# Reordered preparation ahead of eight attention heads, with earlier weight products, output bias and query row

**Profiler page.** One profiled execution on the slowest core, in us unless ns is written; L12 is line 12 of the kernel. 1 busy time (PEld: TensorE's weight loads), 2 busy tenths in 40 slices (PEclk: granted clock), 3 DMA queues, 4 the chain that ended last, 5 costly groups with the idle time before them and its releaser, 6 DMA issues.

```text
span 222.3 us, 3680 instructions; the slowest of 8 cores (219.8 to 222.3 us)
## 1 busy us (share of the span) xinstructions
PE 212.2 (95%) x1523; PEld 196.4 (88%) x1523; DVE 160.4 (72%) x294; ACT 69.8 (31%) x141; POOL 7.0 (3%) x15
## 2 busy tenths in 40 slices
PE   8399999999999999999999999999999999999990
PEld 8398999999999999999999999999887878886760
DVE  0721797999989999999474485766562479995464
ACT  2021654034041040040040040000395978843331
POOL 0400000000010000000000000002030000000000
PEclk9855699999999999999999999999999999999998
DMA  5999005911200202020000000000000000000002
GB/s 120 322 321 327 12 6 133 362 60 77 93 4 0 94 3 94 3 94 0 3 1 0 3 0 3 0 0 3 0 3 0 0 0 0 3 0 0 0 1 94
DMA packets 2976, 12.45 MB, mean 56 GB/s; under 512 B 336, under 2 KB 400, under 8 KB 2320
## 3 DMA queue, kind: packets, MB, share of 16 engines
q1 hardware_dynamic: 2592, 11.40, 15.2%
q10 hardware_dynamic: 368, 0.82, 1.4%
HBM read 11.67 MB, written 0.56 MB: 55 GB/s over the span
## 4 chain that ended last, share of the span: by engine, by line
PE 92%; DMA 4%; ACT 2%; DVE 1%; issue 0%; ACTq 0%; DVEq 0%
PE banks L419 51%; PE banks L468 10%; PE banks L363 6%; PE banks L522 6%; PE banks L504 5%; DMA ring<-in_fc_t 4%; PE banks L371 2%; PE banks L492 2%; PE banks L328 2%; PE banks L438 2%; PE banks L353 1%; PE banks L338 1%; ACT values L596 1%; PE banks L345 1%; PE banks L396 1%; PE banks L443 1%
## 5 line engine op out<-in xcount | busy, mean ns | idle before, releaser
L419 PE MATMUL banks<-values,ring 128*128 128x129 f32 x1024 | 116.1, 275 | 0.0
L419 PEld LDWEIGHTS banks<-values,ring 128*128 128x128 f32 x1024 | 115.1, 192 | 0.2 <-issue 0.2
L795 DVE SCALAR_TENSOR_TENSOR ring<-r_row,p_col,adj_t 128x1024 f32<-128x1024 f32 (+2 forms) x80 | 81.5, 1066 | 16.6 <-PE banks L419 15.6
L555 ACT ACTIVATE values<-v_col 128x8 f32<-128x8 f32 x8 | 1.7, 218 | 81.3 <-PE banks L363 81.3
L814 DVE SCALAR_TENSOR_TENSOR y<-banks,rden,y 128x128 f32<-128x128 f32 x64 | 17.5, 344 | 0.4
L596 ACT ACTIVATE values<-banks,v_col 128x128 f32<-128x128 f32 x64 | 17.3, 380 | 0.0
L363 PE MATMUL banks<-w_val,h_t 128*128 128x128 f32 x128 | 15.6, 275 | 0.0
L363 PEld LDWEIGHTS banks<-w_val,h_t 128*128 128x128 f32 x128 | 14.9, 192 | 0.0
L468 PE MATMUL banks<-conv_hi 128*128 128x512 f32 x34 | 13.8, 405 | 0.0
L468 PE MATMUL banks<-conv_hi,conv_lo 128*128 128x512 f32 x34 | 13.4, 394 | 0.0
L468 PE MATMUL banks<-conv_lo,conv_hi 128*128 128x512 f32 x30 | 11.8, 395 | 0.0
(11 more groups left out here) (145 smaller groups left out, 207.3 us busy)
## 6 DMA issues: line engine op xcount, KB each, us to landing
adj_t<-in_adj_t SPq DMA_DIRECT2D x4, 1024.0 KB, 15.5
r_row<-r_rows SPq DMA_DIRECT2D x7, 512.0 KB, 3.6
layer<-in_raw SPq DMA_DIRECT2D x1, 1472.0 KB, 11.4
ring<-in_fc_t ACTq DMA_DIRECT2D x1, 512.0 KB, 8.5
ring<-in_fp SPq DMA_DIRECT2D x1, 512.0 KB, 9.2
out_t<-ring SPq DMA_DIRECT2D x2, 256.0 KB, 2.0
late<-in_late SPq DMA_DIRECT2D x1, 368.0 KB, 11.7
vecs<-in_vecs SPq DMA_DIRECT2D x1, 336.0 KB, 7.9
```

The lines of the kernel that those rows point to most:

```text
L419: last = pe.matmul(o_block(j, i), block(scores, first + i), values[h % 2][:, t, :], start=(t == 0 and i % 3 == 0), stop=(t == T - 1), skip ...
L555: return act.activation(dst, src, ACT.Copy)
L795: dve.scalar_tensor_tensor(out=ring[:, tile_slot(j, t), cols], in0=r_row[h % R_ROWS][:, cols], scalar=p_col[:, t, h:h + 1], in1=adj_t[:, t ...
```

**Starting point.**

| what | before |
|---|---|
| time, median of 3 runs (lowest) | 224.01 us (223.99) |
| span of the profiled execution, slowest core | 222.3 us |
| span over the cores | 219.8 to 222.3 us |
| busy TensorE / VectorE / ScalarE | 212.2 / 160.4 / 69.8 us |
| chain that ended last, TensorE's share | 92% |
| of that, attention matmuls (L419) | 51% of the span |
| mean granted TensorE clock, slowest core | 0.958 |

**Computes.**

```python
h = jnp.maximum(_layernorm(x, axis=-1), 0.0)
feat_proj = (feats @ fc_w + fc_b).reshape(bs, n, HEADS, dim).transpose(0, 2, 1, 3)   # feats = h
q = feat_proj @ q_w + q_b
k = feat_proj @ k_w + k_b
masked = q + jnp.swapaxes(k, -1, -2) + (1.0 - adj_mat[:, None]) * NEG
attn = jax.nn.softmax(jax.nn.leaky_relu(masked, negative_slope=0.01), axis=-1)
out = (attn @ feat_proj).transpose(0, 2, 1, 3).reshape(bs, n, HEADS * dim)
out = jax.nn.sigmoid(out @ fp_w + fp_b + feats)
x = x + out          # then: second layer norm, convolution, message passing, gates
```

**Patch.** The dummy matmuls go from 12 to 22. `fc_t` is loaded on the SyncE queue behind the first half of `x`; `vecs` and `fp` go to the ScalarE queue behind the second half. On TensorE the value weights of heads 0 to 3 and the output bias are put ahead of the first transposes, those of heads 4 to 7 between the two groups of transposes; all four pieces of the query row's spread are moved up by one step each, two ahead of the key maximum's transpose and two behind it. `fp_b` is added to the output bias by one more matmul, and ScalarE copies the sum out. Head 1's values get PSUM banks of their own (`early_slot`). ScalarE evacuates the second half of the query row before its exponentials, copies the value weights earlier, and makes the query rows after four of head 0's eight value blocks.

```diff
-WARM_UP = 12
+WARM_UP = 22
+        early_slot = bank_pair(3)
-        bout_ps = banks[:, 4, 0:D]
+        bout_ps = banks[:, 2, 0:D]
-        WEIGHT_PARTS = ((0, 1), (1, 4), (4, H))
+        WEIGHT_PARTS = ((0, 4), (4, H))
...
 @blk.sync
             load_x(sp, 0)
-            sp.dma_start(vecs[:, :], vecs_in).then_inc(vecs_loaded, 16)
-            sp.dma_start(fp.rearrange("p h d -> p (h d)"), fp_in).then_inc(fp_loaded, 16)
+            sp.dma_start(fc_t.rearrange("p h i -> p (h i)"), fc_t_in).then_inc(fc_loaded, 16)
...
 @blk.tensor
             def head_values(h):
-                if h == 0:
-                    pe.wait_ge(w_val_ready, 1)
-                else:
+                slot = slot_b
+                if h == 1:
+                    pe.wait_ge(q0_ready_act, 1)
+                    pe.wait_ge(q0_ready, 1)
+                    slot = early_slot
+                elif h > 1:
                     pe.wait_ge(values_ready, T * h)
...
+            def output_bias():
+                pe.wait_ge(fcb_rep_ready, 1)
+                for h in range(H):
+                    pe.matmul(bout_ps, fcb_rep[:, h, :], fp[:, h, :], start=(h == 0), stop=False)
+                pe.matmul(bout_ps, ident, vec("fp_b"), start=False, stop=True).then_inc(bout_product, 1)
+
+            score_biases()
+            value_weights(0)
+            output_bias()
+            turn_h0(0)
+            value_weights(1)
+            turn_h0(1)
+            pe.wait_ge(w_kq_ready, 1)
+            score(0)
+            score(1)
             pe.wait_ge(b_kq_ready, 1)
+            pe.wait_ge(b_out_ready, 1)
             spread_q0(0)
+            spread_q0(1)
             pe.wait_ge(k_part_ready, 1)
             pe.transpose(kt_ps, k_part[:, :], ident).then_inc(k_part_turned, 1)
-            spread_q0(1)
+            spread_q0(2)
+            spread_q0(3)
             pe.wait_ge(k_diag_ready, 1)
             pe.matmul(km_ps, ones[0:H, :], k_diag[:, :], start=True, stop=True).then_inc(k_max_spread, 1)
-            spread_q0(2)
-            spread_q0(3)
-            pe.wait_ge(w_val_ready, 1)
-            value_weights(1)
-            value_weights(2)
+            pe.wait_ge(w_val_ready, 2)
             head_values(0)
...
-                    attend(j, {1: [turn_query_rows], 2: [lambda: head_values(1), output_bias]})
+                    attend(j, {1: [turn_query_rows], 2: [lambda: head_values(1)]})
...
 @blk.scalar
             load_x(act, 1)
-            act.dma_start(fc_t.rearrange("p h i -> p (h i)"), fc_t_in).then_inc(fc_loaded, 16)
+            act.dma_start(vecs[:, :], vecs_in).then_inc(vecs_loaded, 16)
+            act.dma_start(fp.rearrange("p h d -> p (h d)"), fp_in).then_inc(fp_loaded, 16)
+            act.wait_ge(vecs_loaded, 16)
+            copy(fcb_rep, vec("fcb")[:, :, None].to_broadcast([P, H, P])).then_inc(fcb_rep_ready, 1)
...
             copy_value_weights(0)
-            copy(fcb_rep, vec("fcb")[:, :, None].to_broadcast([P, H, P])).then_inc(fcb_rep_ready, 1)
+            act.wait_ge(bout_product, 1)
+            copy(b_out[:, :], bout_ps).then_inc(b_out_ready, 1)
+            copy_h0_t(0)
+            copy_h0_t(1)
+            copy_value_weights(1)
             act.wait_ge(q0_shift_ready, 1)
+            act.wait_ge(q0_product, 4)
+            act.activation(half(r_row[0], 1), half(q0_ps, 1), ACT.Relu, bias=q0_shift[:, 0:1]).then_inc(q0_ready_act, 1)
...
-            copy_value_weights(1)
-            copy_value_weights(2)
...
+                    if h == 0 and t == 3:
+                        query_rows()
...
 @blk.vector
             def start_y():
-                dve.wait_ge(bout_product, 1)
-                dve.tensor_tensor(b_out[:, :], bout_ps, vec("fp_b"), ALU.add).then_inc(b_out_ready, 1)
```

More of the change, by code:

```diff
@@ L339, in value_weights, with turn_h0, score @@
                 last.then_inc(w_product, 1)
-            for part, (a, b) in enumerate(LN_PARTS[0]):
+            def turn_h0(part):
                 pe.wait_ge(ln[0]["s_out"], part + 1)
-                for t in range(a, b):
+                for t in range(*LN_PARTS[0][part]):
                     last = pe.transpose(block(slot_b, t), h0[:, t, :], ident)
                 last.then_inc(h0_turned, 1)
[L347 to L350, removed]
+            def score(part):
                 pe.wait_ge(h0_t_ready, part + 1)
-                for t in range(a, b):
+                for t in range(*LN_PARTS[0][part]):
                     last = pe.matmul(kq_ps[:, t, :], block(h0_t, t), w_kq[:, :], start=True, stop=True)
-            last.then_inc(k_scored, 1)
+                if part == 1:
+                    last.then_inc(k_scored, 1)
             def head_values(h):
-                if h == 0:
-                    pe.wait_ge(w_val_ready, 1)
-                else:
+                slot = slot_b
[4 more added lines that the diff above has]
+                elif h > 1:
                     pe.wait_ge(values_ready, T * h)
-                    pe.wait_ge(w_val_ready, 1 if h < WEIGHT_PARTS[0][1] else 2 if h < WEIGHT_PARTS[1][1] else 3)
                 for t in range(T):
-                    last = pe.matmul(block(slot_b, t), block(h0_t, t), w_val[:, h, :], start=True, stop=True)
+                    last = pe.matmul(block(slot, t), block(h0_t, t), w_val[:, h, :], start=True, stop=True)
                     if t % (T // 2) == T // 2 - 1:
@@ L391, in turn_query_rows @@
                   .then_inc(r_turned, 1)
[L393 to L397, removed]
             def turn_h1(part):
@@ L424, in _ @@
                 if j == 0:
-                    pe.wait_ge(w_val_ready, 3)
-                    attend(j, {1: [turn_query_rows], 2: [lambda: head_values(1), output_bias]})
+                    attend(j, {1: [turn_query_rows], 2: [lambda: head_values(1)]})
                     continue
@@ L430, in _ @@
                 if j == 1:
-                    pe.wait_ge(b_out_ready, 1)
                     pe.wait_ge(r_turned_read, 1)
@@ L557, in _ @@
             load_x(act, 1)
-            act.dma_start(fc_t.rearrange("p h i -> p (h i)"), fc_t_in).then_inc(fc_loaded, 16)
+            act.dma_start(vecs[:, :], vecs_in).then_inc(vecs_loaded, 16)
+            act.dma_start(fp.rearrange("p h d -> p (h d)"), fp_in).then_inc(fp_loaded, 16)
+            act.wait_ge(vecs_loaded, 16)
+            copy(fcb_rep, vec("fcb")[:, :, None].to_broadcast([P, H, P])).then_inc(fcb_rep_ready, 1)
             act.wait_ge(kq_product, 1)
             copy(w_kq[:, :], w_kq_ps).then_inc(w_kq_ready, 1)
-            for part in range(2):
-                act.wait_ge(h0_turned, part + 1)
-                act.activation(half(h0_t, part), half(slot_b, part), ACT.Relu).then_inc(h0_t_ready, 1)
             def copy_value_weights(part):
@@ L569, in copy_value_weights, with copy_h0_t @@
                 copy(w_val[:, a:b, :].rearrange("p h d -> p (h d)"), wval_ps[:, a * D:b * D]).then_inc(w_val_ready, 1)
+            def copy_h0_t(part):
+                act.wait_ge(h0_turned, part + 1)
+                act.activation(half(h0_t, part), half(slot_b, part), ACT.Relu).then_inc(h0_t_ready, 1)
             copy_value_weights(0)
-            copy(fcb_rep, vec("fcb")[:, :, None].to_broadcast([P, H, P])).then_inc(fcb_rep_ready, 1)
+            act.wait_ge(bout_product, 1)
[3 more added lines that the diff above has]
+            copy_value_weights(1)
             act.wait_ge(q0_shift_ready, 1)
+            act.wait_ge(q0_product, 4)
+            act.activation(half(r_row[0], 1), half(q0_ps, 1), ACT.Relu, bias=q0_shift[:, 0:1]).then_inc(q0_ready_act, 1)
             act.wait_ge(k_low_ready, 1)
@@ L578, in _ @@
             act.activation(half(r_row[0], 0), half(r_row[0], 0), ACT.Exp, scale=-HALF_SPAN).then_inc(r0_half_ready, 1)
-            act.wait_ge(q0_product, 4)
-            act.activation(half(r_row[0], 1), half(q0_ps, 1), ACT.Relu, bias=q0_shift[:, 0:1]).then_inc(q0_ready_act, 1)
             act.wait_ge(q0_ready_act, 1)
@@ L586, in _ @@
             act.wait_ge(pv_ready, 1)
-            copy_value_weights(1)
-            copy_value_weights(2)
             def scale_values(h):
+                slot = early_slot if h == 1 else slot_b
                 for t in range(T):
@@ L595, in scale_values @@
                         copy(values[h % 2][:, :, D:W], v_col[:, :, h:h + 1])
-                    act.activation(values[h % 2][:, t, 0:D], block(slot_b, t), ACT.Copy,
+                    act.activation(values[h % 2][:, t, 0:D], block(slot, t), ACT.Copy,
                                    scale=v_col[:, t, h:h + 1]).then_inc(values_ready, 1)
+                    if h == 0 and t == 3:
+                        query_rows()
             def query_rows():
@@ L614, in _ @@
                 if h == 0:
-                    query_rows()
                     store_query_rows()
```

**Outcome.** Change in run time: +1.4%.

The changed kernel took 226.88 us (median of 4 runs, 226.53 to 227.70) against 224.19 us (median of the 4 runs of the old kernel beside it): 2.7 us slower by the medians. The ratio is 1.0136, 1.36% slower, with a 95% interval of 1.0114 to 1.0158; it is taken over runs in the fast state alone, without one old run of 257.09 us, and is not the quotient of the medians (1.012). The forecast was 220.9 us. The profiled execution took 226.64 us.

What follows compares the result with a forecast made beforehand. TensorE was taken to bound the kernel: 1.95 us from the output bias plus 1.7 us from an earlier stream, sum 3.6 us, gave about 220.4 us; with 0.5 us for the clock, 220.9 us, 8 in 10 between 219.0 and 223.2.

Steps and rivals of the forecast that it cites:

- The output bias leaves the attention's stream: Between head 0's tiles on TensorE: 16 output-bias records, 1.95 us, move out into the preparation.
- The chain from the scores to the first attention matmul gets shorter: Before head 0's first tile: query row's second half leaves PSUM before the exponentials, about 0.7 us; value weights move earlier.
- The scores come 0.4 us sooner: Ahead of the attention: scores expected about 0.4 us sooner, within a first attention matmul at about 26.7 instead of 28.4 us.
- The clock holds at 2.4 GHz through the transposes: TensorE before the scores: more dummies and denser work hold full clock; a drop could give back 0 to 2 us, 0.5 taken.
- The way to end slower that the prediction named: Clock stays at 1.2 GHz; 44 dummy records last 9.4 us, scores pushed back 6 to 7 us; about 227 us.
- the prediction's two terms: Output bias out of TensorE's attention stream, 1.95 us, and that stream beginning 1.7 us earlier; sum 3.6 us, about 220.4 us.

**Why the prediction was wrong.**

The change was forecast at 220.9 us, 3 us faster, and came out 2.7 us slower. **The main cause is that `fp` lands 4 to 5 us later, at 14.4 to 15.5 us instead of 9.7 to 10.9, and that the new order puts work that needs it ahead of the transposes.** With the loads alone put back on their old queues the kernel took 223.93 us; by the ratios to the old kernel, 0.9981 instead of 1.0136, that is 3.5 us less (2.95 us by the medians). With the queues of the change but the adjacency held back until `fp` was in, it took 224.02 us. With the new loads alone in the old kernel, where `fp` isn't needed so early, at most 0.2% was lost: 224.54 us.

- **The output bias leaves the attention's stream, 1.95 us: held.** On core 7, from the first attention matmul to the end, 193.9 us became 191.8.
- **The chain from the scores to the first attention matmul gets shorter, by about 1.3 us (0.7 for the query row, the rest from the value weights that moved away): held.** On core 7 it went from 8.8 to 7.0 us, partly because it now ran at full clock.
- **The scores come 0.4 us sooner: this is the step that failed.** They ended 3.2 us later on core 7 (19.6 to 22.8 us) and 5.0 us later on core 2 (19.5 to 24.5). The prediction costed TensorE's records and put the wait for their operands at nothing, without a reason. The question could have been asked: the diff shows that `fp` moves to ScalarE's queue, where it shares the DMA engines with the 4 MB of adjacency on SyncE's, ahead of which it stood before. How unevenly the two queues share, only the new trace showed. TensorE runs in order, so the transposes of rows that were ready at 9.3 us (core 2) waited behind a product whose operand landed at 14.85 us. Where `fp` was in time and the clock held, the step came true: with the loads put back, the two cores that kept the clock ended their scores at 18.9 and 18.7 us, 0.1 and 0.7 us sooner than the same cores before.
- **The clock holds at 2.4 GHz through the transposes, with 0.5 us set aside for a drop: failed too.** The dummies did raise it (44 records in 6.62 us, against 24 in 5.17 before). It then fell on all eight cores between about 10.9 and 13.8 us: on five during the products of two and eight columns, which had waited 1.8 to 2.3 us for `vecs`, and on three behind them, in the wait for `fp`. It came back between about 17.7 and 21.1 us, so that the bias took up to 3.62 us, and no more than 1.95 us on cores that later runs kept at full clock. Two readings of the prediction were off without deciding anything: the old clock fell near 9.1 us, not 9.5 (0.54 granted from 9 to 10 us), and the records added ahead of the scores are 32, not 34 (14 of value weights, 18 of bias).
- **The metric is the slowest core.** With the value weights done early, TensorE idled 2.7 us before the first score tile, where the old kernel had filled that time with them. On some cores the clock fell there, and the first tile took 3.58 us instead of 2.02. Ten dummy matmuls in that wait brought the kernel to 225.29 us, by the ratios to the old kernel (1.0047 instead of 1.0136) 2.0 us less. The median core lost only 1.5 us by the change on die 0, 221.2 to 222.7 us, and 1.4 us on die 1.
- **The way to end slower that the prediction named gave 227 us: the right time, but by luck, as the mechanism was in part another.** It had the clock at half from the start, the dummies lasting 9.4 us and the score weights beginning at 10.4 us. Measured were 6.62 us and 9.40 us. What it had right is that the value weights and the bias ran at half clock ahead of the scores.

With both repairs, loads put back and dummies in the wait, the kernel took 223.15 us, 0.5% faster than before. What is still missing to the 220.4 us that the prediction's two terms gave, before anything was set aside for the clock, goes with the clock near 12 us: the cores that held it had spans of 216.7 to 217.9 us, and those that lost it 219.2 to 221.7 us, with 22 dummies at the start or with 28 (223.01 us). No profile shows it held on all eight cores. The Trainium skill's page "TensorE: Matmul & The Clock Gate", section "HAM oscillation — how this bites in real kernels", blames waits for DMA between bursts of matmuls. The wait at the first tile agrees, though it is a wait for VectorE and not for DMA, since filling it held the clock there on every core of the three kernels with that filling. The fall near 12 us does not need a wait: with the 28 dummies one core's clock fell with 0.06 us between the dummies and the products, so there the measurement goes further than the page. Whether the narrow products are the cause, which of them would have to change, or whether any change holds all eight cores, stays open. What the profiles do show is that the cores that held it were among those whose clock had risen late under the first dummies (56 dummy records in 9.36 us on a core that held it, in 8.20 us on one that had it at half until 18 us).

**What to carry to other kernels.**

When work moves ahead of a step on an in-order engine, look up when each of its operands lands under the new order of loads; a transfer is slowed by what the other queue moves meanwhile, not only by what stands ahead of it. Price a clock won by dummies only as far as the next stretch of waits or narrow products, and not as equal on all cores. With the slowest of eight cores as the metric, a loss that hits any one core counts in full, so compare the spans of the cores before the averages.

**What the runs showed of the hardware.**

- Two queues do not share evenly: 0.46 MB against 1.25 MB in the same 5.55 us, at mean packets of 3.6 and 7.4 KB; while both were busy (9.3 to 12 us) the packets were of like number, 69 and 71.
- A busy TensorE can lose its clock: busy without a wait over 0.06 us on products of two and eight columns, it went from 1.00 to 0.50 granted a few us later on one core, and not on another with the same program.
- One program on eight cores ends in clear groups: with the loads put back and dummies in the wait, spans lay near 217 us (clock 0.994), 219.3 us (0.986 to 0.990) and 221 us (0.982). Their first 44 dummy records, begun at the same time, took 6.89 to 7.82 us.
